# Transformer layer on 8 cores: statistics first, ScalarE drains three output pairs, counts by sum and scan

## The chip, the cores and the metric

One Trainium2 chip; the program runs on all eight of its cores at once, each with its own inputs, with no traffic between them. The metric is the device time of the slowest core in microseconds (us), the median of several runs. In a run's records each core has its own span and its own mean granted clock of TensorE.

## The reference

One layer over x of (8, 1024, 256) in fp32. LayerNorm gives xn. Three things are added to x:

- a decayed scan over the tokens of each sequence, per head: S = lam * S + k v^T, o = q S, then a root-mean-square norm of o, a weight per column, and a product with o_w (256 x 256). Since q and k don't depend on the token, the scan is one decayed running sum of xn per column, times a constant c of each head;
- a shared expert: silu(xn sw1^T) * (xn sw3^T), times sw2^T;
- routed experts: for all 8192 tokens, logits over 8 experts, a softmax, a bias, the best 2 of 4 groups by the sum of their two scores, then the best 2 experts of those. The chosen tokens, grouped by expert, are scaled by their weights, go through that expert, and the result is added at the row `flat_idx`. The reference indexes so that the flat list of choices names rows 0 to 7 only: the routed result lands on the first eight rows of the output, one for each expert index, and every core computes one of these rows ("the row" below) over all 8192 tokens.

```
logits = xf @ w_gate.T;  scores = softmax(logits);  s = (scores + expert_bias).reshape(N, 4, 2)
top_groups = top_k(top_k(s, 2)[0].sum(-1), 2)[1];   topk_idx = top_k(masked, 2)[1]
weights = take_along_axis(original, topk_idx);      counts = bincount(topk_idx.reshape(-1), length=8)
routed_in = xf[flat_idx] * weights.reshape(-1, 1)
routed_out = grouped_mm(silu(grouped_mm(routed_in, w1)) * grouped_mm(routed_in, w3), w2)
out = shared.at[flat_idx].add(routed_out);          x = x + attn(xn) + out
```

## The kernel before

Each engine runs a hand-written list in order; semaphores join them. A core holds its own sequence (1024 tokens, 8 tiles of 128, `own`) for the scan and the shared expert, and reads all 8192 tokens, transposed, for the router (`xt`, seven pieces of 1 MB, 1024 tokens each; the eighth is its own).

**Head.** SyncE issues four loads of `own` (a pair of tiles each), `w_up`, seven pieces `x_t`, `w_down`, `w_o` (L254 to L260). VectorE computes the statistics of a pair in `layer_norm(i)` (L441), GpSimd the factor and shift in `token_scale` (L293). ScalarE normalises the first two pairs (L371), VectorE the last two (L689). TensorE (PE) runs 24 warm-up products, `keep_clock` (L885, L891), then `p_wg` (`gate_mean`), which VectorE needs for `wgx`, the router's weights with their mean taken out (L680 to L683). `transposes(i)` turn a pair of tiles (L796), `copy_x` brings them to `xnt` (L337), `scan` and `e_squares` run on VectorE (L453, L483).

**Router.** `route_own` and `route_x` (L826, L842) put logits and sums of 1024 tokens into the one bank `l_bank`; `route_squares` (L850) adds the squares that ScalarE computes in `squares` (L342). The four chunks of 2048 tokens go in two batches of two: `copy_logits` (L355) and `route_transposes` (L857) hand the batch to VectorE, which goes through `route_stats`, `route_scale`, (ScalarE's `router_exp`, L361), `route_scores`, `route_groups`, `route_ranks`, `own_part`, `route_rows`, `row_parts` (L516 to L666). `route_mean_squares` (L835) adds the mean squares of the scan for the norm, in the second batch; `read_mean_squares` (L489) and GpSimd (L310) make `rms` of them.

**Own output.** `up_part(i, m, n)` (L806) are the shared expert's products, two passes for each half k; `silu` on ScalarE, `gate_mul` on VectorE (L351, L463). `o_part(i)` and `d_part(i)` (L871, L877) compute a pair of tiles of the scan's and the shared expert's output into one bank each; VectorE adds them to `own` with `add_o` (L468, times `rms`) and `add_d` (L477). The next part of a bank waits for that addition. SyncE stores a pair when it is done (L271).

**The row.** For the row, PE computes its own products (L950, L961, L972), and ScalarE, GpSimd and PE make the hidden vectors `a_f`, `b_f` and the matrix `a_blk` (L404 to L420). Counts: `picked` of both batches times ones gives counts by tile and expert in 128 partitions (L980), VectorE copies them, PE sums them with `up_to` (L989), VectorE copies `ends` (L769). `weights(b)` (L747) makes the weights by slot, `ws`, for two chunks at a time, each used in `weight_transposes(q)` (L1004), whose result ScalarE (q = 0) or VectorE (`copy_weights`, L764) copies to `ws_t`. Then for n = 0 to 7: `gather(n)` (PE, two products), silu of it (ScalarE, L428), `reduce(n)` (PE, 16 passes), with gathers two ahead. `d_part(2)`, `o_part(3)` and `d_part(3)` are set between them (L1053 to L1062). A last short chain (L1067 to L1074, L787 to L792) and a store end the program.

The order of the work is the order of these lists. PE's is at L890 to L1074, ScalarE's at L366 to L428, VectorE's at L668 to L792.

## Time and profile before

| what | value |
|---|---|
| median of 3 runs | 101.47 us (100.61 to 102.54) |
| profiled execution | 100.7 us |
| its span, slowest core (6) | 98.8 us |
| spans of the cores 0 to 7 | 94.8, 90.0, 89.7, 91.5, 93.0, 93.2, 98.8, 98.5 us |
| their mean granted clock | 0.928, 0.981, 0.981, 0.963, 0.945, 0.945, 0.837, 0.837 |
| busy on core 6 | PE 88.7 us, DVE 58.0, ACT 42.5, POOL 10.5 |
| waits of PE after 49.4 us on core 6 | 3.4 us |

The span runs from the first to the last instruction of a core. PE is TensorE, DVE VectorE, ACT ScalarE, POOL GpSimd, SP SyncE. The granted clock is a share of 2.4 GHz; 0.50 is 1.2 GHz. The three runs and the profiled execution name the slowest of eight cores, so a cause counts only if it acts there. An fp32 product is two passes of PE, so a call of `T.matmul` shows as two in the counts.

### The profile page before, as it was taken

What the parts mean: (1) busy time and instruction counts of PE and PEld (TensorE: products, weight loads), DVE (VectorE), ACT (ScalarE), POOL (GpSimd) and SP (SyncE); (2) the same over time, 40 slices, a digit from 0 to 9 for tenths busy, and PEclk for the clock granted to TensorE, in tenths of its full rate; (3) what the DMA queues carried; (4) which work ended last, traced back from release to release, by engine and by line L of the source; (5) the groups of instructions that cost most, each with busy time, mean ns of one, the idle gap of its engine ahead of it and who ended that gap; (6) DMA issues with size and microseconds to landing.
All of it is one profiled execution on the core that took longest, in us unless ns stands there. A gap on an engine that the chain in (4) does not pass through costs nothing.

```text
span 98.8 us, 1896 instructions; the slowest of 8 cores (89.7 to 98.8 us)
## 1 busy us (share of the span) xinstructions
PE 88.7 (90%) x750; PEld 54.2 (55%) x750; DVE 58.0 (59%) x196; ACT 42.5 (43%) x56; POOL 10.5 (11%) x30
## 2 busy tenths in 40 slices
PE   4999259999999999999999899969979499999990
PEld 4999144344353453535534683648758286746680
DVE  1094979997100589999199999789573523310010
ACT  0608409996012999600695710230427041248400
POOL 5024456000000000000060100013000000000000
PEclk9999995798888888888888888888888888888888
DMA  2989999999999669796000000020020020020000
GB/s 51 258 193 287 305 313 358 348 338 325 328 350 305 181 209 260 232 297 262 3 0 0 0 0 0 0 109 7 22 85 0 22 85 0 0 106 7 0 7 0
DMA packets 4681, 13.97 MB, mean 141 GB/s; under 512 B 568, under 2 KB 832, under 8 KB 4544
## 3 DMA queue, kind: packets, MB, share of 16 engines
q1 hardware_dynamic: 4216, 13.63, 43.6%
q10 hardware_dynamic: 456, 0.21, 0.9%
q8 instruction: 6, 0.10, 0.4%
q14 instruction: 3, 0.02, 0.1%
HBM read 12.79 MB, written 1.05 MB: 140 GB/s over the span
## 4 chain that ended last, share of the span: by engine, by line
PE 79%; DVE 11%; ACT 3%; issue 2%; POOL 1%; DVEq 0%
PE pair L822 16%; PE pair L867 15%; PE pair L810 14%; PE pair L888 9%; PE pair L1024 6%; PE pair L1035 5%; PE pair L831 3%; PE pair L1010 2%; PE pair L972 2%; PE pair L1000 2%; DVE stats L445 1%; ACT L353 1%; PE pair L860 1%; PE pair L839 1%; DVE xn L689 1%
## 5 line engine op out<-in xcount | busy, mean ns | idle before, releaser
L810 PE MATMUL pair<-xnt,wup 128*128 128x512 f32 x32 | 19.0, 722 | 0.0
L428 ACT ACTIVATE xt<-pair 128x1024 f32<-128x1024 f32 x8 | 8.1, 1024 | 11.5 <-PE pair L1024 11.5
L810 PEld LDWEIGHTS pair<-xnt,wup 128*128 128x128 f32 x32 | 6.4, 224 | 8.3 <-issue 8.3
L888 PE MATMUL pair<-ones 128*128 128x128 f32 x60 | 9.6, 324 | 1.3 <-DVE ones_b L670 1.3
L888 PEld LDWEIGHTS pair<-ones 128*128 128x128 f32 x60 | 8.8, 233 | 1.6 <-DVE ones_b L670 1.3
L822 PE MATMUL pair<-xt,wgx 128*32 128x256 f32 x112 | 9.5, 433 | 0.0
L867 PE MATMUL pair<-wo,e_sb 128*128 128x256 f32 x32 | 9.3, 444 | 0.0
L867 PE MATMUL pair<-wdn,xn 128*128 128x256 f32 x32 | 9.3, 443 | 0.0
L1024 PE MATMUL pair<-a_blk,ws_tr_sb 128*128 128x512 f32 x16 | 6.2, 485 | 2.1 <-DVE ws_tr_sb L766 1.4
L867 PEld LDWEIGHTS pair<-wo,e_sb 128*128 128x128 f32 x32 | 6.7, 221 | 2.3 <-issue 1.3
L348 ACT ACTIVATE sq_b<-xt 128x2048 f32<-128x2048 f32 x4 | 7.4, 1900 | 0.0
L867 PEld LDWEIGHTS pair<-wdn,xn 128*128 128x128 f32 x32 | 6.7, 222 | 1.0
L822 PEld LDWEIGHTS pair<-xt,wgx 128*32 128x32 f32 x112 | 4.0, 121 | 4.6 <-issue 1.9
L359 ACT ACTIVATE l_sb<-pair 128x512 f32<-128x512 f32 x2 | 1.2, 597 | 10.3 <-PE pair L822 10.3
L348 ACT ACTIVATE sq<-xt 128x2048 f32<-128x2048 f32 x3 | 5.6, 1904 | 0.0
L1035 PE MATMUL pair<-xt,ws 128*32 128x128 f32 x128 | 5.6, 309 | 0.0
L801 PE MATMUL pair<-ident,xn 128*128 128x128 f32 x16 | 2.6, 283 | 3.0 <-DVE xn L689 2.8
L310 POOL TENSOR_TENSOR rms<-rms,power 128x8 f32<-128x8 f32 x1 | 1.6, 1634 | 33.0 <-DVE rms L491 33.0
L523 DVE COPY newton_t<-pair 128x32 f32<-128x32 f32 x2 | 0.4, 186 | 8.1 <-PE pair L860 8.1
L1024 PEld LDWEIGHTS pair<-a_blk,ws_tr_sb 128*128 128x128 f32 x16 | 2.8, 216 | 4.1 <-DVE ws_tr_sb L766 1.9
L822 PE MATMUL pair<-sq_b,wsq 128*32 128x256 f32 x64 | 5.0, 437 | 0.0
L1035 PEld LDWEIGHTS pair<-xt,ws 128*32 128x32 f32 x128 | 3.5, 119 | 2.7 <-ACT xt L428 1.4
(175 smaller groups left out, 132.8 us busy)
## 6 DMA issues: line engine op xcount, KB each, us to landing
xt<-x_t SPq DMA_DIRECT2D x7, 1024.0 KB, 17.6
xt<-w SPq DMA_DIRECT2D x4, 512.0 KB, 7.7
own<-x_own SPq DMA_DIRECT2D x4, 256.0 KB, 4.7
sq<-w SPq DMA_DIRECT2D x1, 1024.0 KB, 6.4
out_own<-own SPq DMA_DIRECT2D x4, 256.0 KB
wup<-w_up SPq DMA_DIRECT2D x1, 512.0 KB, 8.4
wdn<-w_down SPq DMA_DIRECT2D x1, 256.0 KB, 20.7
wo<-w_o SPq DMA_DIRECT2D x1, 256.0 KB, 17.6
```

Source lines behind the costliest of these rows:

```text
L348: A.activation(sq_of[a][:, :, h * HALF:h * HALF + HALF], xt[:, :, HALF * j:HALF * j + HALF], ACT.Square).then_inc(sq_ready, 1)
L428: A.activation(s_rows[:, n % ROW_BUFS, :], z[n % 2][:, :], ACT.Silu).then_inc(row_act_ready, 1)
L801: last = T.transpose(tp[i // 2][k][:, (at + t) * P:(at + t + 1) * P], xn[:, OT * i + t, k * P:(k + 1) * P], ident)
L810: last = T.matmul(up[i][2 * m + n], wup[:, k, cols], xnt[:, i, k, :], start=(k == 0), stop=(k == KC - 1))
L822: last = T.matmul(to[:, halves, :], w[:, SLOT * slot:SLOT * slot + SLOT], groups[:, c, halves, :], start=(start and j == 0), stop=(stop an ...
L831: last = T.matmul(to, wgx[:, k, 0:SLOT], xnt[:, c // 2, k, SUB * (c % 2):SUB * (c % 2) + SUB], start=(start and k == 0), stop=False)
L867: last = T.matmul(bank_of[:, t * DIM:(t + 1) * DIM], rows_of(t, k), w[:, k, :], start=(k == 0), stop=(k == KC - 1))
L888: T.matmul(bank[6][:, 0:P], ones[:, :], ones[:, :], start=True, stop=True)
L972: last = T.matmul(p_ab[SLOT * c:SLOT * c + SLOT, :], row_x[:, k, :], w[:, k, 4 * (c % 2):4 * (c % 2) + 4, :].rearrange("p g h -> p (g h)") ...
L1000: last = T.matmul(p_y[SLOT * c:SLOT * c + w.shape[1], :], w, weights[:, c * QTR:(c + 1) * QTR], start=start, stop=stop)
L1024: last = T.matmul(z[n % 2][:, j * TILE:(j + 1) * TILE], ws_t[q][:, at * P:(at + 1) * P], a_blk[:, :, :].rearrange("p t h -> p (t h)"), sta ...
L1035: last = T.matmul(p_acc[SLOT * c:SLOT * c + SLOT, :], ws[:, 8 * n + j, :], s_rows[:, n % ROW_BUFS, j * HID:(j + 1) * HID], start=(n == 0 a ...
```

## The change

- Head: VectorE does the statistics of all four pairs before `top` and `wgx`. 14 warm-up products in place of 24, then 6 behind `p_wg` in place of 2, and 3 behind `transposes(1)`. The first up product starts between the transposes; the four groups of `route_own` go in one call; `qk` moves behind the up products.
- Router: `route_mean_squares` goes into the first batch, so `rms` is read from its bank. Half of `up_part(1, 1, 0)` moves ahead of the second `route_transposes`. ScalarE scales `wo` ahead of the second `copy_logits`, and runs both silus and the row's ahead of `router_exp(1)`.
- Output: ScalarE drains `o_part` 0 to 2 (times `rms`) and `d_part` 0 to 2 into `xt`; VectorE adds these parts to `own` at the end (`add_parts`, four tiles, then two). Pair 3 goes by `add_o` and `add_d` as before. The parts stand ahead of the counts in PE's list, but for half of `d_part(3)`.
- Counts: ones times `picked`, so each partition has all counts; VectorE sums over tiles and scans over experts. `up_to` and its product go.
- Weights: `weights(q)` by chunk, at half the size; two of the three products with `hot` become one.
- SyncE waits for `y_ready` at 1, 1, 2, 3 in place of 1 to 4.

The diff, without new names of semaphores and constants; context is left out but for a few lines:

```diff
-CLOCK_PRODUCTS = 24
+CLOCK_PRODUCTS = 14
+ACT_PAIRS = 3
...
+    o_part_sb = xt[:, 0, 0:ACT_PAIRS * TILE].rearrange("p (t d) -> p t d", d=DIM)
+    d_part_sb = xt[:, 1, 3 * CHUNK:3 * CHUNK + ACT_PAIRS * TILE].rearrange("p (t d) -> p t d", d=DIM)
...
-    count = sb("count", [P, P])
+    count = sb("count", [P, E])
-    past = sb("past", [P, 2 * CT, E + 1])
-    hot = sb("hot", [P, 2 * CT, E])
+    past = sb("past", [P, CT, E + 1])
+    hot = sb("hot", [P, CT, E])
...
-            sp.wait_ge(y_ready, i + 1)
+            sp.wait_ge(y_ready, max(i, 1))
...
         router_exp(0)
-        copy_logits(1)
-        act.wait_ge(params, 1)
+        act.wait_ge(params, 2)
+        copy_logits(1)
-        router_exp(1)
+        router_exp(1)
+        def drain_o(i):
+            act.wait_ge(o_ready, i + 1)
+            for t in range(OT):
+                n = OT * i + t
+                at = (TT * (n % 2)) + n // 2
+                A.activation(o_part_sb[:, n, :], o_bank[:, t * DIM:(t + 1) * DIM], ACT.Copy, scale=rms[:, at:at + 1])\
+                    .then_inc(o_drained, 1)
+        def drain_d(i):
+            act.wait_ge(d_ready, i + 1)
+            A.activation(d_part_sb[:, OT * i:OT * i + OT, :], d_bank.rearrange("p (t d) -> p t d", t=OT), ACT.Copy)\
+                .then_inc(d_drained, 1)
+        act.wait_ge(rms_ready, 1)
+        drain_o(0)
+        drain_d(0)
+        drain_o(1)
+        drain_d(1)
...
+        drain_o(2)
+        drain_d(2)
...
+        def add_parts(at):
+            dve.wait_ge(o_drained, at.stop)
+            V.tensor_tensor(own[:, at, :], own[:, at, :], o_part_sb[:, at, :], ALU.add).then_inc(o_added, 1)
+            dve.wait_ge(d_drained, at.stop // OT)
+            dve.wait_ge(o_added, 1 + at.start // 4)
+            V.tensor_tensor(own[:, at, :], own[:, at, :], d_part_sb[:, at, :], ALU.add).then_inc(y_ready, 1)
         def add_o(i):
...
         def add_d(i):
-            dve.wait_ge(o_added, i + 1)
+            dve.wait_ge(o_added, 3)
...
         def read_mean_squares():
-            dve.wait_ge(lt_ready, 2)
-            V.tensor_scalar(rms[:, :], lt[1].rearrange("p (t r) -> p t r", r=SLOT)[:, 0:OWN_TILES, 2 * STAT],
+            dve.wait_ge(lt_ready, 1)
+            V.tensor_scalar(rms[:, :], lt[0].rearrange("p (t r) -> p t r", r=SLOT)[:, 0:OWN_TILES, 2 * STAT],
...
+        layer_norm(0)
-        layer_norm(0)
         layer_norm(1)
+        layer_norm(2)
+        layer_norm(3)
+        def normalize(i):
+            dve.wait_ge(ln_ready, i + 1)
+            for t in range(OT * i, OT * i + OT):
+                V.tensor_scalar(xn[:, t, :], own[:, t, :], rstd[:, t:t + 1], shift[:, t:t + 1], ALU.mult, ALU.add)\
+                    .then_inc(xn_ready[i], 1)
+        normalize(2)
-        layer_norm(2)
-        layer_norm(3)
-        for i in range(OWN_PARTS // 2, OWN_PARTS):
-            dve.wait_ge(ln_ready, i + 1)
-            for t in range(OT * i, OT * i + OT):
-                V.tensor_scalar(xn[:, t, :], own[:, t, :], rstd[:, t:t + 1], shift[:, t:t + 1], ALU.mult, ALU.add)\
-                    .then_inc(xn_ready[i], 1)
+        normalize(3)
...
+        read_mean_squares()
...
         row_parts(0)
-        read_mean_squares()
+        gate_mul(1, 1)
-        dve.wait_ge(rms_ready, 1)
-        add_o(0)
-        add_d(0)
-        add_o(1)
-        gate_mul(1, 1)
-        dve.wait_ge(count_ready, 1)
-        V.tensor_copy(count[:, :], p_count).then_inc(count_sb, 1)
         row_parts(1)
-        def weights(b):
-            at = slice(2 * CT * b, 2 * CT * b + 2 * CT)
-            shape = [P, 2 * CT, E]
-            if b:
-                dve.wait_ge(ws_step, 2 * b)
-            V.tensor_tensor(past[:, :, 1:E + 1], place[:, at].unsqueeze(2).to_broadcast(shape),
-                            ends[:, :].unsqueeze(1).to_broadcast(shape), ALU.is_ge).then_inc(ws_step, 1)
-            dve.wait_ge(ws_step, 2 * b + 1)
-            if b:
-                dve.wait_ge(ws_ready, 3 * b)
+        def weights(q):
+            at = slice(CT * q, CT * q + CT)
+            if q:
+                dve.wait_ge(ws_step, 2 * q)
+            V.tensor_tensor(past[:, :, 1:E + 1], place[:, at].unsqueeze(2).to_broadcast([P, CT, E]),
+                            ends[:, :].unsqueeze(1).to_broadcast([P, CT, E]), ALU.is_ge).then_inc(ws_step, 1)
+            dve.wait_ge(ws_step, 2 * q + 1)
+            if q:
+                dve.wait_ge(ws_ready, 2 * q)
-            dve.wait_ge(ws_step, 2 * b + 2)
-            for part, w in ((0, row_wh[:, at].bitcast(f32)), (1, row_wl[:, at]), (2, row_wh[:, at].bitcast(f32))):
-                V.tensor_tensor(ws[:, at, part * E:part * E + E], hot[:, :, :],
-                                w.unsqueeze(2).to_broadcast(shape), ALU.mult).then_inc(ws_ready, 1)
+            dve.wait_ge(ws_step, 2 * q + 2)
+            V.tensor_tensor(ws[:, at, :].rearrange("p t (r e) -> p t r e", e=E)[:, :, 0:3:2, :],
+                            hot[:, :, :].unsqueeze(2).to_broadcast([P, CT, 2, E]),
+                            row_wh[:, at].bitcast(f32).unsqueeze(2).unsqueeze(3).to_broadcast([P, CT, 2, E]), ALU.mult)\
+                .then_inc(ws_ready, 1)
+            V.tensor_tensor(ws[:, at, E:2 * E], hot[:, :, :], row_wl[:, at].unsqueeze(2).to_broadcast([P, CT, E]),
+                            ALU.mult).then_inc(ws_ready, 1)
         def copy_weights(q):
-        dve.wait_ge(ends_ready, 1)
-        V.tensor_copy(ends[:, :], p_ends).then_inc(ends_sb, 1)
+        dve.wait_ge(count_ready, 1)
+        V.tensor_reduce(count[:, :], p_count.rearrange("p (t e) -> p e t", e=E), AX.X, ALU.add).then_inc(count_sb, 1)
+        dve.wait_ge(count_sb, 1)
+        V.tensor_tensor_scan(ends[:, :], ones[:, 0:E], count[:, :], 0.0, ALU.mult, ALU.add).then_inc(ends_sb, 1)
-        add_d(1)
+        weights(1)
-        add_o(2)
-        weights(1)
-        add_d(2)
+        weights(2)
+        weights(3)
+        copy_weights(3)
+        add_parts(slice(0, 4))
+        add_parts(slice(4, 6))
-        copy_weights(3)
...
-        def out_products(bank_of, rows_of, w):
-            for t in range(OT):
+        def out_products(bank_of, rows_of, w, tiles):
+            for t in tiles:
...
         def o_part(i):
-                pe.wait_ge(o_added, i)
-            out_products(o_bank, lambda t, k: e_sb[:, k, (OT * i + t) * P:(OT * i + t + 1) * P], wo)\
+                pe.wait_ge(o_drained, OT * i)
+            out_products(o_bank, lambda t, k: e_sb[:, k, (OT * i + t) * P:(OT * i + t + 1) * P], wo, range(OT))\
-        def d_part(i):
+        def d_part(i, tiles=range(OT)):
-                pe.wait_ge(y_ready, i)
+                pe.wait_ge(d_drained, i)
-            out_products(d_bank, lambda t, k: gated[:, i // 2, k, (at + t) * P:(at + t + 1) * P], wdn)\
-                .then_inc(d_ready, 1)
+            last = out_products(d_bank, lambda t, k: gated[:, i // 2, k, (at + t) * P:(at + t + 1) * P], wdn, tiles)
+            if OT - 1 in tiles:
+                last.then_inc(d_ready, 1)
         def keep_clock(n):
...
-        keep_clock(2)
+        keep_clock(6)
+        keep_clock(3)
+        pe.wait_ge(up_in, 16)
+        pe.wait_ge(xnt_ready, 1)
+        up_part(0, 0, 0, [0])
         transposes(2)
-        pe.wait_ge(cst_in, 16)
-        pe.wait_ge(setup, 1)
-        T.matmul(p_qk, heads, qk[:, :], start=True, stop=True).then_inc(qk_sum, 1)
+        pe.wait_ge(xnt_ready, 2)
+        up_part(0, 0, 0, [1])
         transposes(3)
-        pe.wait_ge(xnt_ready, 2)
-        route_own((0, 1), True)
-        pe.wait_ge(up_in, 16)
-        up_part(0, 0, 0)
+        pe.wait_ge(cst_in, 16)
+        T.matmul(p_qk, heads, qk[:, :], start=True, stop=True).then_inc(qk_sum, 1)
-        route_own((2, 3), True)
+        route_own(range(4), True)
+        route_squares(1)
+        pe.wait_ge(setup, 7)
+        up_part(0, 1, 0)
-        route_squares(1)
-        pe.wait_ge(setup, 7)
-        up_part(0, 1, 0)
+        route_mean_squares()
         route_transposes(0)
-        route_x(5)
+        route_x(5)
-        route_mean_squares()
-        up_part(1, 0, 1, [0])
+        up_part(1, 0, 1)
-        up_part(1, 0, 1, [1])
+        pe.wait_ge(silu_ready, 2)
+        up_part(1, 1, 0, [0])
-        pe.wait_ge(silu_ready, 2)
-        up_part(1, 1, 0)
-        pe.wait_ge(l_copied, 2)
+        up_part(1, 1, 0, [1])
+        pe.wait_ge(ms_read, 1)
...
-        pe.wait_ge(row_cols, 1)
...
+        o_part(1)
...
-        o_part(1)
-        pe.wait_ge(picked_ready, NB)
+        d_part(1)
-        for q in range(NCH):
-            last = T.matmul(p_count, picked[:, CT * q:CT * q + CT, :].rearrange("p t e -> p (t e)"), ones_b[:, :],
-                            start=(q == 0), stop=(q == NCH - 1))
-        last.then_inc(count_ready, 1)
-        pe.wait_ge(count_sb, 1)
-        T.matmul(p_ends, count[:, :], up_to, start=True, stop=True).then_inc(ends_ready, 1)
-        d_part(1)
+        o_part(2)
...
+        pe.wait_ge(lt_read, NB)
+        pe.wait_ge(row_en_ready, 1)
+        for k in range(KC):
+            quarters(row_ht[:, k, :], wdn[:, k, :], k == 0, False)
+        for k in range(KC):
+            last = quarters(row_en[:, k, :], wo[:, k, :], False, k == KC - 1)
+        last.then_inc(row_shared, 1)
+        d_part(2)
+        o_part(3)
+        pe.wait_ge(picked_ready, NB)
+        for q in range(NCH):
+            last = T.matmul(p_count, ones_b[:, :], picked[:, CT * q:CT * q + CT, :].rearrange("p t e -> p (t e)"),
+                            start=(q == 0), stop=(q == NCH - 1))
+        last.then_inc(count_ready, 1)
+        d_part(3, [0])
         def weight_transposes(q):
-            pe.wait_ge(ws_ready, 3 * (q // 2) + 3)
+            pe.wait_ge(ws_ready, 2 * q + 2)
...
-        o_part(2)
-        pe.wait_ge(lt_read, NB)
-        pe.wait_ge(ms_read, 1)
-        pe.wait_ge(row_en_ready, 1)
-        for k in range(KC):
-            quarters(row_ht[:, k, :], wdn[:, k, :], k == 0, False)
-        for k in range(KC):
-            last = quarters(row_en[:, k, :], wo[:, k, :], False, k == KC - 1)
-        last.then_inc(row_shared, 1)
+        d_part(3, [1])
-        d_part(2)
-            if n in (0, 1):
-                weight_transposes(n + 2)
-            if n == 0:
-                o_part(3)
-            if n == 1:
-                d_part(3)
+            if n in (0, 2):
+                weight_transposes(n // 2 + 2)
```

## Rows read from the trace of the kernel before

**Rows 1.** Spans and mean granted clock, two of the eight cores
```profile
core 2: 89.7 us, clock 0.981
...
core 6: 98.8 us, clock 0.837
```

**Rows 2.** Windows, core 6 (three), core 0 (two): PE, PEld, DVE, ACT, POOL; PEclk; DMA
```profile
15.00:16.00 1.00, 1.00 (x6) 0.38 (x6) 0.93 (x5) 1.00 (x3) 0.84 (x2) 0.50 0.98 377
18.00:19.00 1.00, 1.00 (x3) 0.30 (x3) 1.00 (x1) 0.98 (x2) 0.00 (x0) 0.80 1.01 352
...
22.00:23.00 1.00, 1.00 (x14) 0.37 (x6) 0.88 (x1) 1.00 (x1) 0.00 (x0) 0.86 0.94 299
...
13.00:14.00 1.00, 0.10 (x1) 0.10 (x2) 0.85 (x4) 0.00 (x0) 0.76 (x2) 0.88 1.10 332
...
20.00:21.00 1.00, 1.00 (x3) 0.53 (x2) 1.00 (x2) 0.72 (x1) 0.00 (x0) 0.71 0.96 299
```

**Rows 3.** Chain that ended last, core 6, in order of time: start, us, what
```profile
23.20 0.23 PE pair L916 x2
...
24.61 2.32 PE pair L810 x4
...
48.85 0.54 PE pair L860 x4
...
93.67 0.75 PE pair L888 x4
```

**Rows 4.** Window from the second transposes to the last reduction, core 6, PE
```profile
49.40:93.70 44.30, 40.93 (x313) 0.81 0.07 25
```

**Rows 5.** Timeline of PE, core 6: start, us, line; idle before and releaser
```profile
56.91 0.66 PE L961 MATMUL pair<-row_sq,avg 128*128 128x1 f32 x4 [0.34 <-POOL row_h L312]
...
66.43 0.43 PE L989 MATMUL pair<-cst,count 128*128 128x8 f32 x2 [0.97 <-DVE count L743]
...
78.70 0.81 PE L1024 MATMUL pair<-a_blk,ws_tr_sb 128*128 128x512 f32 x2 [1.38 <-DVE ws_tr_sb L766]
```

**Rows 6.** Timeline of VectorE, core 6, head and tail
```profile
10.86 0.75 DVE L445 BATCH_NORM_STATS2 stats<-own 128x6 f32<-128x256 f32 x2
...
12.07 0.73 DVE L689 TENSOR_SCALAR xn<-own,rstd,shift 128x256 f32<-128x256 f32 x2
...
20.40 2.48 DVE L486 SCALAR_TENSOR_TENSOR xt<-e_sb,c_sq 128x1024 f32<-128x1024 f32 x2
...
73.95 0.42 DVE L761 TENSOR_TENSOR ws<-hot,row_wh 128x256 f32<-128x256 f32 x1
```

**Rows 7.** Loads of own (L255) and of wup (L256), core 6: issue and landing
```profile
L255 SPq DMA_DIRECT2D own<-x_own x4: 397/420/435, 0.7 to 2.1; - x4
...
DMA to landing us min/median/max: 2.7/4.7/6.9
...
L256 SPq DMA_DIRECT2D wup<-w_up x1: 432/432/432, 2.6 to 2.6; - x1
...
DMA to landing us min/median/max: 8.4/8.4/8.4
```

**Rows 8.** Timeline of PE, core 2, at full level
```profile
31.82 1.07 PE L822 MATMUL pair<-xt,wgx 128*32 128x256 f32 x16
...
44.37 3.60 PE L810 MATMUL pair<-xnt,wup 128*128 128x512 f32 x8
```

**Rows 9.** Timeline of PE, core 6: one output part at 0.81
```profile
62.28 2.39 PE L867 MATMUL pair<-wo,e_sb 128*128 128x256 f32 x8
```

**Rows 10.** ScalarE, core 6: its timeline, then its costliest groups; VectorE's picked
```profile
53.89 1.28 ACT L353 ACT_TABLE_LOAD   x1
55.19 0.60 ACT L353 ACTIVATE xn<-pair 128x512 f32<-128x512 f32 x1
...
L393 ACT ACTIVATE wo<-wo,o_scale 128x256 f32<-128x256 f32 x2 | 0.9, 500 | 0.0
...
62.41 0.43 DVE L642 TENSOR_TENSOR picked<-rank,cst 128x256 bf16<-128x256 bf16 x1
```

12 lines of the change are left out of this document (5 added, 7 removed).

## The prediction

> **What bounds the kernel now.** I read the span and clock of each core first, then the clock by microsecond, the chain of waits of the slowest core, TensorE's (PE's) timeline for its waits, and last the rows that price each operation.
>
> The time is that of core 6. Its span is 98.8 us against 89.7 us on core 2, with the same program: its mean granted clock is 0.837 against 0.981 [rows 1]. The windows say when. On core 6 the level is 0.50 from 15 us to 18.2 us, full to about 22 us, and 0.81 for the rest [rows 2]. Core 0 shows another pattern: half level in the head, about 13.9 to 20.3 us, then full [rows 2]. So PE's pace in the head and its work after it set the end. The chain of waits agrees: through the whole stretch of logits and up products it names PE alone, with route_x(1) ended at 23.20 and the second router transposes at 48.85 + 0.54 = 49.39 us [rows 3]. From 49.40 to 93.70 us it is busy 40.93 us of 44.30 [rows 4], and four waits, 3.38 us, make the rest: from 0.34 us for GpSimd's row_h over 0.97 for the copied counts to 1.38 for the copied weights [rows 5], and between these 0.69 for the first copied weights. After the last reduction 98.8 - 93.67 = 5.13 us follow, which the change doesn't touch [rows 3].
>
> The sum is made against the profiled execution: 98.8 us of span in 100.7 us, so 1.9 us lie around it. The median of the three runs is 101.47 us, 1.0076 times that.
>
> **Part 1, the head (statistics first, 14 + 6 + 3 warm-up products instead of 24 + 2).** Today VectorE, done with the second pair of own tiles, waits for gate_mean behind 24 products, computes wgx, and begins the fourth pair only at 10.86 us [rows 6]; PE waits for its xn. After the change nothing of PE stands ahead of the statistics. The four own loads land 2.7 to 6.9 us after issue, the last issued at about 2.1, so at 9.0 us [rows 7]: a pair costs VectorE 1.2 us (10.86 to the xn work at 12.07), so the fourth is done at 10.2, and GpSimd's 1.1 us for rstd and shift follow. xn of the third pair is ready at 11.0, of the fourth (behind top and wgx, 0.6 us, and its own 0.73) at 12.4.
> The up products no longer stand behind all transposes. They start when wup has landed: issued 2.59, plus 8.4, is 11.0 us [rows 7]; with a semaphore 11.1. From there to the end of route_x(1): eight up passes 3.55 us (3.60 on core 2, at full level), two groups of four transposes 1.3, 16 own passes and 16 of route_x(1) at 0.89 each (the row's 1.07 less its overlap with the next), the qk product 0.1: 6.75 us at full level [rows 8]. The own products now use all four column groups in one call, where today two times eight passes take 1.78 us at half level and about another 0.9. That would end at 17.85. But PE has gaps here as before: 14 products, at half of today's 7.2 us a little over, end near 5.4 us, and then it runs in short bursts between xn, the xnt copies and wup. I take one half-level stretch as core 6 has now, 3.2 us, which costs 1.6 [rows 2]. So 19.45 us against 23.20 today [rows 3]: **3.75 us earlier**. The fourth xn (12.4) is there before PE asks for it (13.6 or later). The rest of the first stretch is the same list of products at the same level of 0.81 and one half of an up product more ahead of the second transposes (1.16 us, half of 2.32 [rows 3]). The second transposes end 3.75 - 1.16 = 2.6 us earlier, at **46.8**.
> Bounds: no half-level stretch, 1.6 us better; two in a row, as on core 0, 1.6 worse [rows 2]. A fall to 0.81 that comes 3 us earlier costs 0.19 x 3 = 0.6 more.
> The cover: the qk product moves behind the up products, so VectorE's c_col waits for it and the scans and e_sq end near 25.5 instead of 20.40 + 2.48 = 22.9 us [rows 6]. route_mean_squares now needs e_sq in the first bank, ahead of route_squares(3), which PE reaches near 26: no wait, and without that margin 0.5 us. Its 16 passes move from the second bank's list into the first's and cost nothing in total; VectorE's first batch starts 1.05 us later for them, out of the 3.75 gained.
>
> **Part 2, row silu ahead of router_exp(1).** ScalarE now runs both silus and the row's before Exp. I count from the end of the second transposes, t = 0: six up passes at 0.54 to 3.2 us, row products 0.67 to 3.9, row_act and row_up to 4.35, table 1.28, Exp 0.44: the exponentials stand at 6.1 instead of 4.5 us (the second silu's table load starts at 53.89) [rows 10]. Behind it on ScalarE stand drain_o(0) and row_ht. VectorE waits from 5.1, after both gate products, then takes 8.1 us (53.9 to the 62.84 at which picked ends, less add_o(0)'s 0.8) to picked and 1.8 to the row weights: 14.2 and 16.0 [rows 10]. PE wants picked only after o_part(3). The 0.34 us wait goes: row_h is ready at 4.9, PE wants it at 6.2.
> The new order puts a table load ahead of the first row silu in the tail, 1.28 us [rows 10], behind ws_t[0].
> The row shows 1.28 us for the load and the next ACTIVATE 0.01 us behind it (53.89 + 1.28, then 55.19) [rows 10]. The Trainium skill, page "ScalarE: Activation LUTs", section "What ACT_TABLE_LOAD costs", adds a drain of about 1.38 us to every switch. By that the first row silu of the tail would end at 31.0 instead of 29.6 and push gather(2) by 0.8 us, of which the wait for the third weights hides most; the trace shows no such drain, so the sum goes without it.
>
> **Part 3, ScalarE drains three output pairs.** VectorE loses three add_o (0.87 us a pair) and three add_d (0.68) in the middle, ScalarE gains six scaled 128x256 ACTIVATEs (0.50 us each as wo's, or up to 0.60: 3.0 to 3.6 us) and three of 128x512 (0.60) [rows 10]. PE's list from t = 0: o(0) ends 6.2, row transposes 7.1, d(0) 9.4, o(1) 11.7, ab 14.0, d(1) 16.2, its transposes 16.7, o(2) 18.9, row quarters 19.7, d(2) 21.8, o(3) 23.9, at 2.1 to 2.3 us a part [rows 9]. Each part needs the drain before the last: o(1) needs o(0) drained at 7.1 (PE asks 9.4); o(2) needs 12.7 (asks 16.7); d(2) 16.9 (asks 19.7); o(3) 20.0 (asks 21.8); d(3) 22.5 (asks 24.2). Smallest margin 1.7 us, over the 0.6 that the dearer price adds. row_en, on GpSimd behind a_step, is there at about 18.7 (asks 19.0): no wait, 0.3 us of room. The additions to own (2 x 1.3 and 2 x 0.7 by the 0.68 of 512 elements) move behind copy_weights(3); with add_o(3) and add_d(3) they end about when the reductions do, and acc_sb stands behind them: 0 to 0.4 us, I take 0.
>
> **Part 4, counts.** The stationary and moving sides swap, so every partition has the counts: the sum over 16 tiles (0.28 to 0.41 us) and a scan (0.12 to 0.24) replace a copy, a PE product (0.43 us [rows 5]) and a second copy. The 0.97 us wait goes.
>
> **Part 5, row weights by chunk, o and d ahead of them.** All that is left of the tail is now in one dense piece, with less to fill waits. From the counts at 24.2 us: sum, scan, and four operations at half width (0.25 to 0.42 each, 0.42 at full width [rows 6]) 1.8 us, to 26.0; half of d(3) covers 1.05, so PE waits 0.75. Transposes 26.55, the other half 27.6, gather(0) and (1) 29.0, transposes 29.5. VectorE's copy ends 30.15, so gather(2) waits 0.65; weights(2) stands behind that copy and ends 31.45, so the third transposes wait 0.6. From there PE has five gathers (0.74), eight reductions (0.65), one group of transposes (0.52): the reductions end at about 41.4. New waits 2.0 us; bounds 0.5 (the two later ones hidden) and 4 (each stage late by another 0.5). Against 44.28 now: -1.16 (up half moved ahead), -3.38 (waits), -0.43 (product), +2.0 gives 41.3.
>
> **Sum.** 46.8 + 41.4 + 5.13 = 93.4 us of span, 95.3 us of execution, and 95.3 x 1.0076 = **96.0 us**, 5.4% less. Measurement of this kernel can tell about 2% from no change.
>
> **Rivals.**
> (a) The head stays at full level: 1.6 us less, 94.4. For: core 0 and core 6 fell at different times under the same program, so it is partly chance. Against: cores 0 and 6 both fell after such gaps [rows 2]. Chance 0.15.
> (b) No core is at 0.81. Core 2 by the same sum: 89.7 less its own four waits (2.46, 1.23, 0.69 and 1.38 us in PE's timeline there) and the product, plus 2.0, is 85.5; less a head gain of 0 to 2.6 us, 83 to 85.5 us of span and about 87 us in all. Against: core 6 fell in the execution shown, and the three runs are no faster than it. The Trainium skill, page "TensorE: Matmul & The Clock Gate", says the power limiter takes a whole die to 13/16 some microseconds after a third core runs dense products; the trace agrees in the level, 0.81 on core 6, and not in the die: cores 4 and 5 beside it have a mean of 0.945. Chance 0.07.
> (c) The tail gives its gain back: without fillers every weights, transpose, copy, gather step is waited for; 4 us in place of 2.0, 98.1. For: the 1.38 us wait is of that kind. Chance 0.13.
> (d) The change doesn't do what it says in the head: PE is held there by other waits (xnt copies, squares on ScalarE, the scans) and the second transposes end only 0 to 1 us earlier: 97.8 to 99.7, I take 98.9. For: the router products use each piece of x as it lands and each square as ScalarE makes it. Against: PE is 3.75 us earlier and ScalarE's list too. Chance 0.13.
> (e) Slower: PE stays at half level from 11 us through the middle, since its warm-up is cut and the router products now wait for transfers and squares as they come. Each microsecond at half costs 0.5; above +2% it needs 7.5 us more than the sum, so 15 us more at half. For: core 0 took over 6 us to come back. Against: it came back, with PE busy [rows 2]. Then about 104. Chance 0.04.
> The forecast itself has 0.48, with 94.9 to 97.5 as its own range.
>
> **How the numbers follow.** Faster by over 2% (under 99.4): the forecast, (a), (b), (c), nearly all of these, and 0.08 of (d): 0.88. Within 2%: 0.05 of (d) and some of (c) and of the forecast's edge: 0.08. Slower: (e): 0.04. The range from 91 to 99.8 leaves out (b), (e) and a little of (d), and holds the bounds of the head (1.6 either way) and of the tail (-1.5, +2).
>
> **What would show it.** On the slowest core: up products starting at about 11 us; a stretch at 0.50 near 11 to 15 us; route_x(1) ending near 19.5; the second transposes at 46 to 48; no PE wait between them and the counts; waits of about 0.75, 0.65 and 0.6 us in the tail; Exp of the second batch 6 us after the transposes; acc_sb not later than 0.4 us after the last reduction. A wait of PE on o_drained or d_drained, a wait of over 1 us for e_sq or for squares in the head, or a tail from the counts to the last reduction over 19 us would make the prediction wrong.

## The result and the profile after

The changed kernel takes 84.41 us (median of 4 runs, 84.31 to 84.67) against 101.33 us (100.61 to 102.54) for the kernel before on the same chip: a ratio of 0.834, 95% interval 0.829 to 0.838. The forecast of 96.0 us missed it by 11.6 us, and the range that began at 91.0 does not hold it. The profiled execution took 84.5 us for a span of 82.7, so 1.8 us lie around it, as before (1.9).

The span and granted clock of each core of the changed kernel, to be laid beside [rows 1]:

```profile
core 0: 82.6 us, clock 1.000
core 1: 82.3 us, clock 0.998
...
core 6: 81.5 us, clock 1.000
core 7: 82.7 us, clock 1.000
```

No core is at 0.81 and none falls to half level before its last 3 us; the eight spans lie within 1.2 us, where before they lay 9.1 apart [rows 1]. The windows of core 7, the slowest (time, length, busy time of each engine, then the clock, DMA share and GB/s), against [rows 2]:

```profile
9.00:10.00 1.00, 0.02 (x1) 0.00 (x0) 0.97 (x6) 1.00 (x2) 0.77 (x2) 1.00 1.10 365
11.00:12.00 1.00, 1.00 (x6) 0.67 (x6) 0.85 (x5) 0.66 (x2) 0.81 (x3) 1.00 0.92 279
...
17.00:18.00 1.00, 1.00 (x24) 0.65 (x20) 1.00 (x2) 0.98 (x2) 0.00 (x0) 1.00 1.00 344
...
40.00:41.00 1.00, 1.00 (x7) 0.75 (x6) 0.93 (x4) 0.98 (x2) 0.00 (x0) 1.00 0.83 270
```

Behind the warm-up PE has one hole in the head, about 1 us before 10.09, and the level stays full through it. Now PE's timeline of the same core, which answers to [rows 3 to 5] and [rows 8, 9]: start, duration, line, operation, and in brackets the idle time and what ended it.

```profile
10.09 0.66 PE L833 MATMUL pair<-ident,xn 128*128 128x128 f32 x4 [1.07 <-ACT xn L373]
...
11.31 1.10 PE L842 MATMUL pair<-xnt,wup 128*128 128x512 f32 x2
...
16.79 1.05 PE L854 MATMUL pair<-xt,wgx 128*32 128x256 f32 x16
...
24.04 1.07 PE L871 MATMUL pair<-xt,wsq 128*32 128x256 f32 x16 [0.48 <-DVE xt L516]
...
40.37 0.60 PE L892 MATMUL pair<-ident,l_sb 128*128 128x128 f32 x4
...
56.92 0.43 PE L1024 MATMUL pair<-wdn,row_ht 128*32 128x64 f32 x16 [0.63 <-POOL row_en L325]
...
63.35 0.66 PE L1050 MATMUL pair<-ident,ws 128*128 128x128 f32 x4 [0.99 <-DVE ws L790]
...
67.13 0.72 PE L1064 MATMUL pair<-a_blk,ws_tr_sb 128*128 128x512 f32 x2 [0.79 <-DVE ws_tr_sb L795]
68.31 0.66 PE L1050 MATMUL pair<-ident,ws 128*128 128x128 f32 x4 [0.46 <-DVE ws L790]
...
75.52 1.83 PE L1075 MATMUL pair<-xt,ws 128*32 128x128 f32 x48
...
78.30 0.39 PE L1095 MATMUL pair<-cst,acc_sb 128*128 128x8 f32 x2 [0.31 <-DVE acc_sb L819]
```

The up products begin at 11.31, route_x(1) (the row at 16.79) hands over at about 17.8, and the second router transposes (40.37, with the next products 0.43 behind) end at 40.8. From 11.31 to the last reduction at 77.3 there are five waits, 3.35 us: e_sq, row_en, and three in the tail. VectorE's timeline shows what those in the tail and after it hang on:

```profile
61.48 0.29 DVE L798 TENSOR_REDUCE count<-pair 128x8 f32<-128x128 f32 x1 [4.42 <-PE pair L1039]
61.81 0.18 DVE L800 TENSOR_TENSOR_SCAN ends<-ones,count 128x8 f32<-128x8 f32 x1
...
63.01 0.28 DVE L790 TENSOR_TENSOR ws<-hot,row_wl 128x128 f32<-128x128 f32 x1
...
77.35 0.69 DVE L511 TENSOR_TENSOR own<-own,pair 128x512 f32<-128x512 f32 x1
77.96 0.28 DVE L819 COPY acc_sb<-pair 128x128 f32<-128x128 f32 x1
```

VectorE had been idle 4.42 us when the counts came, so it could have begun earlier on what PE waits 0.99 us for. And acc_sb stands behind the last output addition, so it starts 0.7 us after the last reduction. So the result is made up as 40.8 + 36.5 + 5.4 = 82.7 us, where the forecast said 46.8 + 41.4 + 5.1 = 93.4.

### The profile page after: what moved, and what is told of

The parts are those of the page before. It is cut to its first block, busy times and chain, and to the rows that moved or that the text cites. A ratio compares the mean times of both kernels' runs of the same rounds, so it can differ in the third digit from the quotient of the medians.

```text
span 82.7 us, 1890 instructions; the slowest of 8 cores (81.5 to 82.7 us)
## 1 busy us (share of the span) xinstructions
PE 73.9 (89%) x742; PEld 47.7 (58%) x742; DVE 58.0 (70%) x197; ACT 46.4 (56%) x65; POOL 9.8 (12%) x30
## 4 chain that ended last, share of the span: by engine, by line
PE 59%; DVE 22%; DMA 6%; issue 3%; ACT 3%; POOL 2%; POOLq 0%; SPq 0%; DVEq 0%
PE pair L842 16%; PE pair L899 15%; PE pair L854 10%; DMA own<-x_own 6%; DVE e_sb L483 6%; DVE xt L516 3%; PE pair L1064 3%; PE pair L1050 3%; DVE own L496 2%; PE pair L1006 2%; DVE own L493 2%; PE pair L1024 2%; PE pair L833 2%; PE pair L921 1%; PE pair L1075 1%
## 5 line engine op out<-in xcount | busy, mean ns | idle before, releaser
L842 PE MATMUL pair<-xnt,wup 128*128 128x512 f32 x32 | 16.0, 611 | 0.0
L842 PEld LDWEIGHTS pair<-xnt,wup 128*128 128x128 f32 x32 | 5.3, 189 | 5.0 <-issue 4.9
L899 PE MATMUL pair<-wdn,xn 128*128 128x256 f32 x32 | 8.1, 391 | 0.0
L899 PE MATMUL pair<-wo,e_sb 128*128 128x256 f32 x32 | 7.7, 382 | 0.0
L854 PE MATMUL pair<-xt,wgx 128*32 128x256 f32 x112 | 7.4, 382 | 0.0
L899 PEld LDWEIGHTS pair<-wdn,xn 128*128 128x128 f32 x32 | 5.7, 190 | 1.6 <-issue 0.8
L795 DVE CAST ws_tr_sb<-pair 128x512 fp32r<-128x512 f32 x3 | 2.1, 691 | 3.5 <-PE pair L1050 3.5
L413 ACT ACTIVATE xt<-pair 128x512 f32<-128x512 f32 x3 | 1.8, 598 | 3.7 <-PE pair L899 3.7
L373 ACT ACTIVATE xn<-own,shift,rstd 128x256 f32<-128x256 f32 x4 | 2.2, 595 | 3.0 <-POOL shift L302 3.0
L1050 PE MATMUL pair<-ident,ws 128*128 128x128 f32 x16 | 2.5, 279 | 1.4 <-DVE ws L790 1.4
```

The costliest lines, as they stand in the source:

```text
L373: A.activation(xn[:, t, :], own[:, t, :], ACT.Identity, bias=shift[:, t:t + 1], scale=rstd[:, t:t + 1]).then_inc(xn_ready[i], 1)
L842: last = T.matmul(up[i][2 * m + n], wup[:, k, cols], xnt[:, i, k, :], start=(k == 0), stop=(k == KC - 1))
L854: last = T.matmul(to[:, halves, :], w[:, SLOT * slot:SLOT * slot + SLOT], groups[:, c, halves, :], start=(start and j == 0), stop=(stop an ...
L899: last = T.matmul(bank_of[:, t * DIM:(t + 1) * DIM], rows_of(t, k), w[:, k, :], start=(k == 0), stop=(k == KC - 1))
L1050: last = T.transpose(p_wst[:, j * P:(j + 1) * P], ws[:, t:t + 4, :].rearrange("p t r -> p (t r)"), ident)
```

## The experiments

The theory: the steps of the list are right, and the missing 10.7 us of span are TensorE's clock. Its rival: the list itself became shorter than I counted. Each ratio is against the kernel before on the same chip; the times of the kernel before differ by chip and stand with each set. No kernel below leaves out any part of the reference.

**First set.** Kernel before 101.36 us (median of 7, 100.98 to 102.25).

The head of the change put into the kernel before: 14 + 6 + 3 warm-up products, statistics first, up products between the transposes, all own products in one call.

```
-CLOCK_PRODUCTS = 24
+CLOCK_PRODUCTS = 14
...
+            layer_norm(2)
+            layer_norm(3)
+            normalize(2)
...
-            keep_clock(2)
+            keep_clock(6)
...
+            keep_clock(3)
+            up_part(0, 0, 0, [0])
+            transposes(2)
...
+            route_own(range(4), True)
```

> The kernel before with the head of the change alone (statistics first, 14 + 6 + 3 warm-up products, up products between the transposes, one call for the own products, qk behind them). Theory G (the gaps of the head bring the clock down: first to 0.50, then to 0.81 on one die): with the head's gaps gone no core shows 0.50 in the head nor 0.81 after it, and the time falls from 101.3 to 87 to 90 us, most of the whole gain. Theory L (the load of the middle and tail brings 0.81, whatever the head): 0.81 stays on some cores and the time is 97 to 99 us.

It took 89.55 us (88.28 to 89.85), ratio 0.876 (0.863 to 0.890), as theory G had it. No core is at 0.81: the lowest mean is 0.961. The head alone brings 11.8 of the 17 us, three times the 3.75 that I gave it. The waits of the old middle and tail are there still, and the one for row_h is larger at full level, since PE now reaches it sooner. PE's timeline of its slowest core, core 1:

```profile
47.90 0.78 PE L966 MATMUL pair<-row_sq,avg 128*128 128x1 f32 x4 [2.47 <-POOL row_h L312]
59.36 0.39 PE L994 MATMUL pair<-cst,count 128*128 128x8 f32 x2 [1.09 <-DVE count L747]
...
70.01 0.73 PE L1029 MATMUL pair<-a_blk,ws_tr_sb 128*128 128x512 f32 x2 [1.38 <-DVE ws_tr_sb L770]
```

The wait for row_h that [rows 5] show with 0.34 us is 2.47 us here: the slow PE had covered the rest.

The rest of the change with the old head (the same edit the other way round):

```
-CLOCK_PRODUCTS = 14
+CLOCK_PRODUCTS = 24
...
+            T.matmul(p_qk, heads, qk[:, :], start=True, stop=True).then_inc(qk_sum, 1)
+            route_own((0, 1), True)
+            up_part(0, 0, 0)
```

> The changed kernel with the head of before. Theory G: half level near 11 to 20 us on all cores and 0.81 on some after it, 95 to 98 us. Theory L (the old order of the middle and tail made 0.81): no core at 0.81, half level in the head costs 1.6 to 3.2 us, 87 to 90 us.

It took 99.87 us (99.41 to 100.6), ratio 0.978 (0.966 to 0.990): some 2% faster, above the 95 to 98 us that I expected. The middle and tail alone thus bring 1.5 us and the head alone 11.8, 13.3 in all, where the two together bring 17. That fits a slow PE that covers waits: at 0.81 the rest of the change has less to save. In the profiled execution all eight cores are slow (core: span, clock):

```profile
core 0: 97.1 us, clock 0.838
...
core 7: 95.8 us, clock 0.856
```

The windows of its core 0, and then of core 7:

```profile
16.00:17.00 1.00, 1.00 (x5) 0.35 (x2) 1.00 (x2) 1.00 (x1) 0.75 (x1) 0.50 0.97 360
...
22.00:23.00 1.00, 1.00 (x16) 0.38 (x8) 0.97 (x1) 1.00 (x2) 0.00 (x0) 0.89 0.93 299
...
24.00:50.00 26.00, 26.00 (x244) 11.45 (x237) 14.51 (x59) 12.06 (x12) 1.64 (x1) 0.81 0.72 236
```

```profile
10.00:16.00 6.00, 2.83 (x25) 2.14 (x25) 5.12 (x25) 1.79 (x5) 2.63 (x6) 1.00 0.98 324
16.00:22.00 6.00, 6.00 (x39) 2.45 (x35) 5.86 (x7) 5.97 (x6) 1.21 (x2) 1.00 1.00 344
...
22.00:23.00 1.00, 1.00 (x20) 0.60 (x18) 1.00 (x2) 1.00 (x2) 0.00 (x0) 0.89 1.09 360
...
24.00:50.00 26.00, 26.00 (x236) 11.68 (x235) 15.10 (x61) 13.58 (x14) 1.64 (x1) 0.81 0.71 238
```

Of the three other executions, one has all eight cores at 0.81 too, one has six, and one has cores 6 and 7 alone. Core 0 fell to 0.50 first, as core 6 did before [rows 2]; core 7 was at full level until 22 us, and both go to 0.81 between 22 and 23 us. So a core can go to 0.81 without a half-level stretch of its own. Its neighbour, core 6, had one, and what a neighbour's stretch does isn't tested.

One thing holds in all 16 executions in which the level of 0.81 shows (a core's mean below 0.86; the disturbed execution of the second set is left out): the cores at it are whole pairs of neighbours, 0 and 1, 2 and 3, 4 and 5, 6 and 7, one to four pairs at a time, and never one core of a pair alone. In the kernel before it was the pair 6 and 7.

The spread of the warm-up products alone, undone in the changed kernel:

```
-CLOCK_PRODUCTS = 14
+CLOCK_PRODUCTS = 24
...
-            keep_clock(6)
+            keep_clock(2)
...
-            keep_clock(3)
```

> The changed kernel with 24 + 2 + 0 warm-up products in place of 14 + 6 + 3; all else of the change stays. Theory W (the spread of the warm-up products keeps the level up): the level falls in the head on some cores, 1.6 us or more are lost, and with theory G 0.81 comes back: 86 to 98 us. Theory S (the early statistics and up products close the gaps by themselves): 84 to 85.5 us, no half level.

85.24 us (84.98 to 85.3), ratio 0.838 (0.832 to 0.844), clock full on every core, as theory S had it. The change itself had 0.834 (0.829 to 0.838) in the result's set; the intervals overlap, so the 0.8 us between the two times are not clear of noise. The clock's gain doesn't come from where these products stand. The kernel without the last nine of them follows in the second and fourth sets.

Twelve products that compute nothing needed, where PE idles in the head of the kernel before. PE's timeline of that kernel's core 6 shows the gap:

```profile
12.86 0.66 PE L801 MATMUL pair<-ident,xn 128*128 128x128 f32 x4 [2.15 <-DVE xn L689]
```

```
             transposes(1)
+            keep_clock(12)
             transposes(2)
```

> The kernel before with 12 more warm-up products in PE's 2 us gap between the second and third transposes of the head; they do no work of the kernel. Theory G: no half level in the head, no 0.81 after it, 89 to 92 us although nothing useful was added. Theory L: half level gone, 1.6 us gained, 0.81 stays, 99 to 100 us.

92.69 us (92.63 to 92.76), ratio 0.912 (0.904 to 0.919), 0.7 us above the range of theory G and 6 below that of theory L. No useful work is shortened or moved, so the 8.7 us come from the level. The windows of its slowest core, core 7:

```profile
15.00:16.00 1.00, 0.70 (x6) 0.54 (x8) 0.93 (x6) 0.23 (x1) 0.00 (x0) 1.00 0.97 340
18.00:19.00 1.00, 1.00 (x3) 0.41 (x3) 0.96 (x2) 1.00 (x2) 0.00 (x0) 1.00 0.94 328
...
24.00:50.00 26.00, 26.00 (x264) 12.74 (x262) 19.24 (x79) 16.22 (x17) 1.63 (x1) 1.00 0.75 239
```

The 26 us from 24 on are at 1.00 where [rows 2] had 0.81. On this chip the gain is thus 8.7 us of level by filling the gap, 3.1 more for the rest of the new head (92.69 to 89.55), and about 5 for the middle and tail (to the 84.41 of the result, which is from another set).

**Second set.** Kernel before 96.55 us (median of 7, 93.72 to 96.74): on this chip some cores are at half level for a time (means from 0.928 up), and no execution shows 0.81. So the fall to 0.81 seems to depend on the chip too.

The changed kernel without its 6 + 3 filling products:

```
-            keep_clock(6)
...
-            keep_clock(3)
```

> The changed kernel without its 6 + 3 filling products; 14 are left at the start, all else stays. Theory G (gaps bring the level to 0.50, and the common rise brings 0.81 on the chip): PE idles from about 6.9 to 8.4 and in 9 to 11 us, more than in the kernel before the change between 10.7 and 14.3, so the level falls on most cores and 0.81 follows: 90 to 97 us. If the early start of the up products (11.3 us) is enough by itself: no half level, 84 to 86 us.

Three executions took 87.42 to 87.88 us, mean clocks down to 0.957: half level, but no 0.81, so neither of the two ranges. The profiled one, 179.84 us, was disturbed and shows nothing; the kernel stands in the fourth set again.

A new hole and a later half-level stretch in the changed kernel, to see whether fall and rise bring 0.81:

```
             pe.wait_ge(setup, 7)
+            pe.wait_ge(xt_in[3], 16)
             up_part(0, 1, 0)
```

> The changed kernel with one wait added: up_part(0,1,0), at 18.6 us, waits for the fourth piece of x too (about 23 us), so PE idles some 4 us on every core, in the dense stretch instead of in the head. The wait itself costs 2 to 4 us. Theory G as a rule for any place (a fall to 0.50 and a common rise bring 0.81): half level for 3 us from about 22 us, then 0.81 to the end on some or all cores: 97 to 101 us. Theory H (only the head's gap does it, before the dense stretch begins): half level, then 1.00: 88 to 90.5 us.

91.58 us (91.2 to 92.16). PE's timeline on core 6, and its windows:

```profile
24.11 3.75 PE L842 MATMUL pair<-xnt,wup 128*128 128x512 f32 x4 [5.69 <-DMA xt<-x_t]
```

```profile
22.00:23.00 1.00, 0.00 (x0) 0.00 (x0) 1.00 (x2) 1.00 (x1) 0.00 (x0) 1.00 1.12 369
24.00:25.00 1.00, 0.89 (x1) 0.50 (x2) 0.00 (x0) 0.00 (x0) 0.00 (x0) 0.50 1.11 332
...
30.00:60.00 30.00, 30.00 (x286) 15.95 (x276) 23.25 (x91) 18.18 (x25) 2.08 (x2) 1.00 0.44 137
```

The level fell within the 5.7 us hole and came back to full, and the time lies 1 us above the range of theory H. On a chip where the kernel before has no 0.81 this doesn't tell the theories apart. The kernel stands in the third set again:

> The kernel of e6_late_hole once more: on the chip of that run the kernel before showed no 0.81 either, so it could not tell the theories apart. If the kernel before is at 101 us here: theory G for any place says 0.81 after the common rise and 97 to 101 us; theory H (only the head's gap) says 91 to 92 us as in e6. If the kernel before is at 96.5 us here, it is again no test.

It took 91.89 us (91.65 to 92.0; before 96.65, at 0.81 in one of 7). And in the fourth:

> The kernel of e6_late_hole once more (a 4 to 5 us hole of PE at 18.6 us on every core). If the kernel before is at 101 us here: 97 to 101 us if the rise from half level brings 0.81 wherever it falls, 91 to 92 if only in the head. If the kernel before is at 96.5 us: 91 to 92 by both, and the question stays open.

It took 91.95 us (91.88 to 92.35; before at 0.81 in three of 7). In 13 executions of the three, none is at 0.81. That speaks against fall and rise as the trigger at any place, but weakly: the old head brought 0.81 in 0, 1 and 3 of 7 executions on these chips, and the hole was never tried on the chip where it was 7 of 7.

Counts one part earlier, with d_part(2), o_part(3) and d_part(3) as fillers between the stages of the tail, and the output additions ahead of copy_weights(1):

```
-            d_part(2)
-            o_part(3)
             pe.wait_ge(picked_ready, NB)
...
-            d_part(3, [0])
+            d_part(2)
...
             weight_transposes(0)
-            d_part(3, [1])
+            o_part(3)
             gather(0)
...
             weight_transposes(1)
+            d_part(3)
```

> The changed kernel with the counts ahead of d_part(2), both last output parts used as fillers between the weight transposes and the gathers, and the first four own tiles added before copy_weights(1). The tail's waits of the changed kernel are 0.99, 0.79 and 0.46 us, and acc_sb is 0.7 us late behind the additions. If they are the tail's price (order theory): 81.5 to 83 us. If the vector engine or ScalarE's order puts new waits in their place: 84 to 85.

81.20 us (81.03 to 81.26), a little under the range that I expected and 3.2 us under the changed kernel's 84.41 (from another set; it took 84.92 in a third). PE's waits behind the first up products, on its slowest core 0, are now two:

```profile
24.13 1.07 PE L871 MATMUL pair<-xt,wsq 128*32 128x256 f32 x16 [0.47 <-DVE xt L516]
56.93 0.43 PE L1024 MATMUL pair<-wdn,row_ht 128*32 128x64 f32 x16 [0.55 <-POOL row_en L325]
```

The three tail waits (2.24 us) and the 0.7 us of acc_sb are gone: they were the price of an order, not of the weights by chunk.

In addition the qk product ahead of the first up product:

```
             keep_clock(3)
+            T.matmul(p_qk, heads, qk[:, :], start=True, stop=True).then_inc(qk_sum, 1)
             pe.wait_ge(up_in, 16)
```

> The kernel of e7_counts_early with the qk product ahead of the first up product, so that c_col, the scans and e_sq don't wait for PE. VectorE waits 2.9 us for it in the changed kernel and PE 0.5 us for e_sq at 24 us. Expected: e_sq ends at 21 to 22 us, the PE wait goes, 0.3 to 0.6 us less than e7. If cst lands later than 10.7 us, PE waits for it ahead of the up products and nothing is gained.

80.58 us (80.46 to 80.65): the 0.47 us went, and 0.61 for row_en is PE's only wait behind the head.

**Third set.** Kernel before 96.65 us (median of 7, 96.31 to 101.49).

The changed kernel itself, as the base of this set.

> The changed kernel itself once more, beside the runs that follow. Theory G: no core below 1.00, whatever the chip, 84 to 85 us; the kernel before may be 101 us (0.81 on some cores) or 96.5 us (half level in the head alone), by the chip.

84.92 us (84.74 to 86.27), ratio 0.880 (0.875 to 0.884). The kernel is as fast as in the result; only the kernel before is faster here. The change is worth 17% where that one falls to 0.81, and 12% where it mostly doesn't.

VectorE adds the output parts again, at their old places:

```
-            drain_o(0)
...
-            drain_d(0)
-            drain_o(1)
...
+            add_o(0)
             route_ranks(1)
             own_part(1)
+            add_d(0)
+            add_o(1)
```

> The changed kernel with VectorE adding all output parts out of PSUM again, at the places that they had before the change; ScalarE drains nothing. All else of the change stays. If the drains matter (theory D): o_part(1) waits for VectorE, which is busy with the routing groups until 51 us where PE asks at 48, and the routing chain is 2 us longer: PE waits of 3 us or more, 87 to 89 us. If they don't (the routing chain has 4.4 us of room ahead of the counts): 84 to 85.5 us.

89.91 us (89.61 to 90.87), ratio 0.934 (0.918 to 0.951), above the 87 to 89 that I expected: ScalarE's drains are worth 5.0 us. PE's timeline on core 4, then on core 7:

```profile
51.49 3.78 PE L897 MATMUL pair<-wo,e_sb 128*128 128x256 f32 x8 [3.19 <-DVE own L496]
```

```profile
56.28 1.97 PE L897 MATMUL pair<-wdn,xn 128*128 128x256 f32 x8 [1.34 <-DVE own L504]
```

3.19 us are the wait; the row's own 3.78 us for 8 products, which take 1.89 at full level, show half level behind it. Core 7 has the 3.19 us too, and then, at full level, a second wait of 1.34 us that the slow PE of core 4 covers. Its span is 86.2 us and core 4's 88.1, so the waits alone cost most of the 5.0 and the half level some 2 us more. The windows from 47 to 60 us have core 4 and core 7 at

```profile
47.00:60.00 13.00, 9.81 (x40) 5.54 (x39) 11.24 (x40) 0.60 (x1) 0.00 (x0) 0.74 0.05 21
...
47.00:60.00 13.00, 8.47 (x48) 5.64 (x47) 11.61 (x39) 1.40 (x6) 0.55 (x3) 1.00 0.06 21
```

Cores 1 and 7 stayed at full level; the slowest core, which sets the time, did not.

router_exp(1) back between the two silus:

```
             silu(1, 0)
+            router_exp(1)
             silu(1, 1)
...
-            router_exp(1)
```

> The changed kernel with router_exp(1) between the two silus again, the row silu behind it: three table loads in the middle in place of two. The scaled logits are there at 46.0 us, so the second silu comes at 48 and the row at 48.6, where PE asks for row_h at 46: PE waits 2.5 to 3.5 us ahead of the row products, as the 2.46 us of before, and with a gap that long the level may fall to 0.50 on some cores: 87 to 90 us. If the room ahead of the counts absorbed it: 84 to 85 us; PE's list has no room, so I don't expect that.

91.51 us (90.77 to 92.17), ratio 0.952 (0.942 to 0.962), above the 87 to 90 that I expected: the order of the silus and Exp is worth 6.6 us, of which the prediction had 0.34. PE's timeline on core 2, and a window behind:

```profile
49.07 0.99 PE L994 MATMUL pair<-row_sq,avg 128*128 128x1 f32 x4 [3.30 <-POOL row_h L314]
```

```profile
50.00:51.00 1.00, 1.00 (x4) 0.79 (x4) 1.00 (x6) 0.29 (x2) 0.00 (x0) 0.50 0.00 0
```

Again a wait of 3.3 us and then half level, here on all eight cores.

**Fourth set.** Kernel before 96.8 us (median of 7, 95.02 to 101.36): three executions at 100.5 to 101.36 and 0.81, the others at full or half level. The kernel without the filling products again:

> The kernel of e5_no_fill once more (the changed kernel without its 6 + 3 filling products). Three of its four executions there took 87.4 to 87.9 us, with half level on some cores and no 0.81, beside a kernel before that had no 0.81 either. If the kernel before is at 101 us here and theory G holds (a fall to 0.50 in the head and the rise from it bring 0.81), this one is at 94 to 99 us; if 0.81 needs the long list of the old head, 87 to 88.5. If the kernel before is at 96.5 us here: 87 to 88.5 by both.

88.13 us (87.44 to 88.42): some cores at half level in the head (means from 1.000 down to 0.957), none at 0.81. So the nine filling products save 3 us or a little more. That the new order without them keeps 0.81 away is likely and not shown: eight executions have none, on chips where the kernel before has it in none and in three of 7.

Last, the qk-early kernel with GpSimd's row_rms and row_en ahead of its a_parts step:

```
+                .then_inc(row_en_ready, 1)
             pool.wait_ge(a_step, 3)
             G.tensor_tensor(a_parts[:, :, 2, :], ...
```

> The kernel of e8_qk_early with GpSimd's three row_rms and row_en operations ahead of its a_parts, which waits for a_step. PE waits 0.6 us for row_en there, at 56 us, the only wait of PE after the head; it should go: 79.8 to 80.3 us. If the a_parts then come late for PE, nothing is gained, 80.6.

The five executions took 80.03, 80.41, 81.9, 81.94 and 81.97 us. In the first two every core's mean is at least 0.997; in the other three one or two cores are at 0.978 or 0.979, which fits one half-level stretch (the profile is of an execution without it, so its place and cause aren't shown). PE has no wait behind the head any more, and 80.03 us is the lowest time seen, inside the range that I expected. But the median, 81.9, is above it and above the 80.58 of the version before it, from another chip, so a gain isn't shown. Both beat the changed kernel.

## Why the prediction was wrong, step by step

**The step that failed** is in part 1: "I take one half-level stretch as core 6 has now, 3.2 us, which costs 1.6", and, on it, "the rest of the first stretch is the same list of products at the same level of 0.81". Neither level came. Without the stretch my own sum gave 17.85 us for the end of route_x(1), and it ended at about 17.8. From there the list at 0.81 was to take 46.8 - 19.45 = 27.35 us; at full level it took 40.8 - 17.8 = 23.0, the 0.48 us wait among it: 27.35 x 0.81 + 0.48 = 22.6. So of the 6.0 us by which the second transposes came earlier than forecast, 1.6 are the missing half-level stretch and 4.4 the missing 0.81 (5.2, less 0.8 for the wait and a rest). The tail was to take 41.4 us. Core 2 of the kernel before, at full level in this stretch, had its last reductions end at 84.9 (the row below) and its second transposes at 44.4 [rows 8], 40.5 us; less its own waits (5.76) and the product (0.43), less the up half (1.16 at 0.81, so 0.94) and plus my 2.0 us of new waits this is 35.4. It took 36.5 with 2.9 us of waits. So the 4.9 us by which the tail was shorter are level too, 6.0 less 1.1 for waits and rest.

```profile
84.88 0.71 PE L888 MATMUL pair<-ones 128*128 128x128 f32 x4
```

**Why I held on to 0.81.** I took it as a trait of the slowest core. Rival (b) said what would happen without it (about 87 us), with a chance of 0.07; the result is (b) and (a) at once, and I had given no case to the two together. "The three runs are no faster than it" showed only that the old head has this level on that chip: the edit is in the head, just ahead of the fall. The head of the change alone, the old head alone and the twelve products show, on one chip, that the level hangs on the head: 0.81 in all 7 executions of the kernel before and all 4 with the old head put back, in none of 13 with the new or the filled one.

The Trainium skill, page "TensorE: Matmul & The Clock Gate", Part 1, says that the peak-current limiter takes a whole die to 13/16 once a third core of it runs dense products, and holds that while the load lasts. By that rule rival (b) was excluded. The traces disagree: with the changed kernel eight cores run at 1.00 with PE busy for 89% of the slowest core's span, and before, cores 6 and 7 alone were at 0.81, a pair and not a die. With the old head in the changed kernel the profiled execution has all eight at it, as the rule has it, and another has one pair.

**Part 1, timing.** The up products started at 11.31 (said 11.1), but not because wup landed then, which was the reason given: on core 7 it landed at 10.3 (issued 2.6, plus 7.7), and they stand without a gap behind the second transposes, which waited 1.07 us for xn, and the three filling products. The 14 first products ended at 6.3 and not at 5.4. So the agreement at 11.31, and with it part of that at 17.8, is luck. The cover failed: e_sq was ready at 24.0 (said 25.5), but PE, which nothing slowed, reached its products at 23.6 and not near 26, and waited 0.48 us; I had named 0.5 for that.

**Part 2.** Right in direction, mis-sized: the exponentials stood 5.7 us after the second transposes (46.09 + 0.45, less 40.8; said 6.1), and row_h was not waited for. But what the order saves is not the 0.34 us of [rows 5]: at full level it is 6.6, half of it the wait and half the level behind it. The table load in the tail cost 1.28 us with the ACTIVATE right behind it, as the ScalarE timeline of core 7 shows, and no wait of PE:

```profile
64.66 1.28 ACT L451 ACT_TABLE_LOAD   x1
65.96 2.95 ACT L451 ACTIVATE xt<-pair 128x1024 f32<-128x1024 f32 x3
```

**Part 3.** No wait for a drain, as forecast; 0.42 us for one 128x256 ACTIVATE in a pair, under my 0.50. row_en missed: 0.63 us waited where I had 0.3 us of room. acc_sb missed: 0.7 us late, above my 0 to 0.4. I did not see that taking the additions from VectorE is worth 5.0 us at full level, 3.19 of it one wait.

**Part 4.** The sum took 0.29 and the scan 0.18 us, within what I gave them, and the 0.97 us wait is gone.

**Part 5.** Waits of 0.99, 0.79 and 0.46 us, 2.24 in all, against 0.75, 0.65 and 0.6, 2.0: the mechanism and the place of each were right, the first a quarter of a microsecond dearer.

**Two misreadings.** Core 0 of the kernel before did not stay at full level after the head: it fell to 0.50 again at 54.7 us, as cores 4 and 5 did near 53, each at the end of its 2.46 or 2.47 us wait for row_h. Read in time, this would have shown that such a wait costs more than its length. And rival (d) should have come to 97.6 to 98.6 us by its own condition (1.6 to 2.6 us lost against the forecast) in place of 97.8 to 99.7.

**What stays open.** Which trait of the old head brings 0.81. The twelve products in its 2 us gap took it away; a core needs no half-level stretch of its own for it (core 7 above), and a later hole didn't bring it where it could be tried. Why whole pairs of neighbours go together isn't tested either. The kernel before was at 0.81 in all 7 executions on one chip and in none, one and three of 7 on the others.

## What to carry to other kernels

Where cores of one program differ in granted clock, the level is part of what an edit can move: work out the sum at each level, and give the full level real weight when the edit fills a gap of TensorE just ahead of the fall. A wait that is short in a trace at low level may be a long one under cover: read waits from a core at full level (2.46 us on core 2 for the 0.34 of core 6). A wait of some 3.2 us cost, on the slowest core, about 2 to 3 us more behind it (5.0 us for the 3.19 of the additions, 6.6 for the 3.3 of the Exp order), so it is worth filling, best with work from elsewhere in the list. Useless products helped in the head; behind these waits they weren't tried.
